# Output tile summed into yy, the output layer read right behind the scaled add

### What does this kernel compute?

```python
# x: [16, 2048, 1024]
h = layernorm(x)
q, k, v = h @ WQ.T, h @ WK.T, h @ WV.T
scores = where(tril(q @ k.T / 32) == 0, -inf, ...)
x = x + layernorm(softmax(scores) @ v)            # attention half
h = layernorm(x); h = h * rsqrt(mean(h * h) + 1e-6)
s = 127 / clip(max(abs(h)), 1e-5)
hq = clip(round(h * s), -128, 127) / s            # row by row
x = x + layernorm(hq @ (w_int8 * scale).T + bias) # output layer
```

### What was edited?

The sum goes into `yy` and is stored from there. GpSimd issues the residual load of the tile two on right behind its sum and ahead of the store. `ep_d` waits until the store of the tile before has landed, in place of the sum, since it overwrites `yy`. One semaphore counts the stores. `ep_d` moves to right behind `ep_b`, and `ep_e` behind `ep_bs`; on ScalarE `finish` moves ahead of `stat_3` and of the exponentials of turns with more than one score piece. The loads of the next sequence that overwrite `xc` or `yy` have their waits changed to match.

```diff
@@ -168,7 +168,7 @@
 
     q_in = [nc.alloc_semaphore(f"q_in{i}") for i in range(2)]
     xr_in = [nc.alloc_semaphore(f"xr_in{i}") for i in range(2)]
-    o_out = [nc.alloc_semaphore(f"o_out{i}") for i in range(2)]
+    o_out = nc.alloc_semaphore("o_out")
     v_max = nc.alloc_semaphore("v_max")
     a_exp = nc.alloc_semaphore("a_exp")
     a_ph = nc.alloc_semaphore("a_ph")
@@ -340,10 +340,8 @@
             if n >= (2 * EC + 3 if s else EC + 3):
                 wait_full(SY, "KG", s, (n - 3) // EC, (n - 3) % EC)
             elif s:
-                slot = h_slot[s, n]
                 wait_full(SY, "AV", s - 1, NCH - 1, 1)
-                if slot:
-                    SY.wait_ge(o_out[slot - 1], 16 * s * NCH // 2)
+                SY.wait_ge(g_o, s * NCH)
             ld(hs[h_slot[s, n]].rearrange("p a f c -> p (a f c)"), h_d[n % EC],
                h_in[h_slot[s, n]])
 
@@ -364,7 +362,7 @@
                 else:
                     wait_full(SY, "V", s, (w - 4) // 16, (w - 4) // 8 % 2, 3)
             elif s:
-                SY.wait_ge(g_o, s * NCH)
+                SY.wait_ge(o_out, 16 * s * NCH)
             if s == 0 and w < EC:
                 SY.wait_ge(vs_out[w % 2], 16 * (w // 2 + 1))
             ld(wvs[w % 4].rearrange("p a c -> p (a c)"), wvs_d[w // EC % 2, w % EC],
@@ -602,16 +600,14 @@
                         G.tensor_tensor(ln_c[:, 1], lf_buf(s + 1, 0, c), ln_c[:, 0],
                                         ALU.subtract).then_inc(g_lo, 1)
                 G.wait_ge(a_z, t + 1)
-                G.tensor_tensor(xc[i % 2], xc[i % 2], yy, ALU.add).then_inc(g_o, 1)
+                G.tensor_tensor(yy, xc[i % 2], yy, ALU.add).then_inc(g_o, 1)
                 G.wait_ge(g_o, t + 1)
+                if i + 2 < NCH:
+                    load_xr(s, i + 2)
                 G.dma_start(out=out_d[s, TAU[i] * 128:(TAU[i] + 1) * 128, :],
-                            in_=xc[i % 2]).then_inc(o_out[i % 2], 16)
-                if i + 2 < NCH:
-                    G.wait_ge(o_out[i % 2], 16 * (t // 2 + 1))
-                    load_xr(s, i + 2)
+                            in_=yy).then_inc(o_out, 16)
         SYN = nc.gpsimd
-        for b in range(2):
-            SYN.wait_ge(o_out[b], 16 * NSEQ * NCH // 2)
+        SYN.wait_ge(o_out, 16 * NSEQ * NCH)
 
 
     def pe():
@@ -906,9 +902,11 @@
                     stat_1(s, i - 1)
                 if K == 1:
                     probabilities(s, i + 1)
+                if 0 <= i - 2 < NCH:
+                    finish(s, i - 2)
                 if 0 <= i - 1 < NCH:
                     stat_3(s, i - 1)
-                if K == 2:
+                if K > 1:
                     probabilities(s, i + 1)
                 if nxt and i == NCH - 3:
                     norm(s + 1, 0, 0)
@@ -916,10 +914,6 @@
                     norm(s + 1, 0, 2)
                 if nxt and i == NCH:
                     kg_step(s + 1, 0, 0)
-                if 0 <= i - 2 < NCH:
-                    finish(s, i - 2)
-                if K >= 3:
-                    probabilities(s, i + 1)
                 if nxt and i in (NCH - 3, NCH - 2):
                     norm(s + 1, 0, 1 + 2 * (i - NCH + 3))
                 if nxt and i == NCH:
@@ -1072,7 +1066,7 @@
 
             t, b = s * NCH + i, 32 + 32 * (i % 2)
             if i:
-                V.wait_ge(g_o, t)
+                V.wait_ge(o_out, 16 * t)
             for h in range(2):
                 wait_full(V, "FF", s, i, h)
                 V.scalar_tensor_tensor(yy[:, h * 512:h * 512 + 512], PS[4 + h], col(b + 17),
@@ -1141,53 +1135,35 @@
 
                     score_out(s, i + 1, 0)
                     row_max(s, i + 1)
+                if e2:
+                    ep_d(s, i - 2)
+                if K == 1:
+                    p_lo(s, i + 1)
                 if e1:
                     ep_bs(s, i - 1)
-                if K == 1:
-                    p_lo(s, i + 1)
-                    if e2:
-                        ep_d(s, i - 2)
-                        ep_e(s, i - 2)
-                    if e1:
-                        ep_c(s, i - 1)
-                elif K:
+                if e2:
+                    ep_e(s, i - 2)
+                if K > 1:
 
                     score_out(s, i + 1, 0)
                     if e1:
                         ep_c(s, i - 1)
-                    score_out(s, i + 1, 1)
-                    if e2 and K > 2:
-                        ep_d(s, i - 2)
-                    if K > 3:
-                        score_out(s, i + 1, 2)
-                    if e2 and K > 2:
-                        ep_e(s, i - 2)
-                    if K > 2:
-                        score_out(s, i + 1, K - 1)
+                    for k in range(1, K):
+                        score_out(s, i + 1, k)
                     row_max(s, i + 1)
                     if nxt and i in (NCH - 3, NCH - 2):
                         norm_a(s + 1, 0, 2 * (i - NCH + 3))
-                    if e2 and K == 2:
-                        ep_d(s, i - 2)
                     p_lo(s, i + 1)
-                    if e2 and K == 2:
-                        ep_e(s, i - 2)
                     if nxt and i in (NCH - 3, NCH - 2):
                         norm_a(s + 1, 0, 1 + 2 * (i - NCH + 3))
                 elif nxt and i == NCH:
 
-                    ep_d(s, i - 2)
                     kg_step(s + 1, 0, 0)
-                    ep_e(s, i - 2)
                     ep_c(s, i - 1)
                     kg_step(s + 1, 0, 1)
                     kg_step(s + 1, 0, 2)
-                else:
-                    if e1:
-                        ep_c(s, i - 1)
-                    if e2:
-                        ep_d(s, i - 2)
-                        ep_e(s, i - 2)
+                elif e1:
+                    ep_c(s, i - 1)
 
     sync()
     pool()
```

### What did one profiled run look like?

One profiled execution on the slowest core, in us unless ns is written; L12 is line 12 of the kernel. 1 busy time (PEld: TensorE's weight loads), 2 busy tenths in 40 slices (PEclk: granted clock), 3 DMA queues, 4 the chain that ended last, 5 costly groups with the idle time before them and its releaser, 6 DMA issues.

```text
span 1728.6 us, 21551 instructions; the slowest of 8 cores (1711.8 to 1728.6 us)
## 1 busy us (share of the span) xinstructions
PE 1597.2 (92%) x7552; PEld 735.4 (43%) x7552; DVE 711.4 (41%) x1478; ACT 374.5 (22%) x697; POOL 136.9 (8%) x125
## 2 busy tenths in 40 slices
PE   7989999999999999899558999999999999999972
PEld 3434444444444444344223444444444444444430
DVE  4432222210245656555545222221125565565654
ACT  4433132210202212121322322221110221212211
POOL 0000000000101111010121000000010110101102
PEclk9999999999999999999779999999999999999986
DMA  8597565633425242345462646572342433334221
GB/s 254 151 283 213 158 189 159 180 106 122 127 56 115 66 105 59 101 92 151 121 176 80 166 127 174 155 186 83 123 138 49 108 93 79 81 84 112 75 61 61
DMA packets 230249, 216.88 MB, mean 125 GB/s; under 512 B 177792, under 2 KB 177792, under 8 KB 230144
## 3 DMA queue, kind: packets, MB, share of 16 engines
q1 hardware_dynamic: 220928, 181.96, 39.9%
q0 software_dynamic: 9216, 33.56, 6.0%
HBM read 130.55 MB, written 41.94 MB: 100 GB/s over the span
## 4 chain that ended last, share of the span: by engine, by line
PE 62%; DMA 13%; DVE 11%; issue 7%; ACT 3%; POOL 3%; SPq 0%; DVEq 0%; ACTq 0%; POOLq 0%
PE ps L670 6%; PE ps L671 6%; PE ps L672 6%; PE ps L654 6%; PE ps L655 6%; PE ps L656 6%; DMA xc<-x 5%; DMA out<-xc 4%; PE ps L690 4%; PE ps L688 4%; PE ps L689 4%; PE ps L710 3%; PE ps L712 3%; PE ps L711 3%; POOL xc L605 3%
## 5 line engine op out<-in xcount | busy, mean ns | idle before, releaser
L688 PE MATMUL ps<-kgh,qb 128*128 128x512 bf16 (+3 forms) x640 | 220.0, 348 | 8.4 <-DVE row L992 8.4
L689 PE MATMUL ps<-kgl,qb 128*128 128x512 bf16 (+3 forms) x640 | 219.8, 348 | 0.0
L690 PE MATMUL ps<-kgh,qb 128*128 128x512 bf16 (+3 forms) x640 | 219.6, 348 | 0.0
L710 PE MATMUL ps<-vh,pt 128*128 128x512 bf16 x544 | 207.5, 381 | 8.9 <-DMA pt<-pp 8.9
L724 PE MATMUL ps<-wfb,qt 128*128 128x512 bf16 x512 | 134.5, 423 | 82.4 <-DMA qt<-qn 62.5
L712 PE MATMUL ps<-vh,pt 128*128 128x512 bf16 x544 | 207.5, 382 | 0.0
L711 PE MATMUL ps<-vl,pt 128*128 128x512 bf16 x544 | 207.5, 381 | 0.0
L670 PE MATMUL ps<-wvs,lt 128*128 128x512 bf16 x448 | 169.8, 379 | 1.0 <-DMA wvs<-wv_s 1.0
L671 PE MATMUL ps<-wvs,lt 128*128 128x512 bf16 x448 | 169.8, 379 | 0.0
L672 PE MATMUL ps<-wvs,lt 128*128 128x512 bf16 x448 | 169.8, 379 | 0.0
L963 DVE TENSOR_TENSOR kgl<-ps,kgh 128x512 bf16<-128x512 f32 x64 | 44.1, 691 | 238.6 <-ACT kgh L814 238.6
(11 more groups left out here) (116 smaller groups left out, 2018.8 us busy)
## 6 DMA issues: line engine op xcount, KB each, us to landing
wvs<-wv_s SPq DMA_DIRECT2D x128, 256.0 KB, 3.1
hs<-h_s SPq DMA_DIRECT2D x40, 512.0 KB, 4.0
xc<-x POOLq DMA_DIRECT2D x32, 512.0 KB, 4.9
qb<-q_s SPq DMA_DIRECT2D x32, 512.0 KB, 4.8
out<-xc POOLq DMA_DIRECT2D x32, 512.0 KB, 3.4
xin<-x SPq DMA_DIRECT2D x28, 512.0 KB, 5.0
q_s<-lt SPq DMA_DIRECT2D x28, 512.0 KB, 4.1
wst<-wq SPq DMA_DIRECT2D x8, 512.0 KB, 5.4
```

The source lines that it names most:

```text
L688: T.matmul(ps[:, 0:w], q[:, 0, j], kgh[:, r], start=(j == 0), stop=False)
L689: T.matmul(ps[:, 0:w], q[:, 0, j], kgl[:, r], start=False, stop=False)
L690: t = T.matmul(ps[:, 0:w], q[:, 1, j], kgh[:, r], start=False, stop=(j == EC - 1 and k + 1 < len(ws)))
L710: T.matmul(ps, hi, vh[:, o], start=(b == 0), stop=False)
```

### How long did it take before?

| | |
|---|---|
| time, median of 3 runs | 1727.25 us |
| time of the profiled execution | 1731.33 us |
| its span on the slowest core (the others 1711.8 to 1724.7) | 1728.6 us |
| TensorE matmul busy | 1597.2 us (92%) |
| VectorE busy | 711.4 us (41%) |
| ScalarE busy | 374.5 us (22%) |
| GpSimd busy | 136.9 us (8%) |
| share of the chain that ended last: TensorE, DMA, VectorE | 62%, 13%, 11% |
| on that chain: residual loads into xc, stores from xc, GpSimd's add | 5%, 4%, 3% |
| mean granted TensorE clock | 0.968 to 0.971 |

### What was predicted before the run?

At the sequence ends a loop through the residual tile, not TensorE, was taken to pace the kernel. Savings of 22, 5, 12 and 16 us less about 3 us made 52 us: 1675 us, range 1658 to 1700 us.

### Did it help?

The edit saved 2.6% of the run time.

The kernel takes 1684.22 us (median of 4), against 1728.67 us for the kernel before in the same comparison: a ratio of 0.9737, 95% interval 0.9717 to 0.9756, some 44 us saved.

The account below looks back on a forecast made before the run.

Parts of the forecast that it names:

- a loop through the residual tile paced the sequence ends: Attention's sequence ends: residual load, scaled add, output layer, GpSimd's sum and store pace the kernel; TensorE busy only 61.45 of 100 us.
- the 20 us or so that were estimated: Loop turns near 20 us against some 26 before, below what TensorE needs for most tiles.
- the store on the loop was the point, and the order an addition: Residual loop: the change takes the store off it; moving the output layer's read up takes several more microseconds per turn.
- the 3 us forecast for it: Last turn: taking the store off the loop removes its landing, 2.95 us, and a short issue gap.
- The first sequence's end, 22 us expected in 800 to 900 us: Of 38.6 us idle there, some 22 us come back, since the next sequence's normalisation keeps part of the turn long.
- The bulk of the first sequence, 5 us expected: Ahead of the 800 to 900 us stretch, 5 us come back from shorter stalls.
- The second sequence, 12 + 16 - 3 = 25 us expected: Some 12 us of stalls before the last attention product, some 16 us of last residual waits, against about 3 us delay.
- The 3 us by which the earlier output read was to delay the last quantisation: Second sequence's end: the output read, now earlier, delays the last quantisation by about 3 us.
- The rival, VectorE held until the previous store has landed: VectorE stops at the output read on every tile, TensorE stalls in the bulk: about 1715 us; within 2% had chance 0.16.
- the prediction made an exception: First sequence's end: yy's next writer does not come most of a turn later; GpSimd is also held by the next normalisation.

### Why was the prediction right, and where its steps were not?

**The main cause.** The kernel became 44 us faster (1684.22 against 1728.67 us) because the loop that ran through the residual tile became shorter than TensorE's work per turn. The loop goes from the scaled add through the output layer's read, ScalarE's normalisation and GpSimd's sum to the load of the tile two on. What shortened it enough was the new order, not the new buffers: with the order alone the kernel took 1674.72 us, with the buffers (the sum into yy and the load ahead of the store) alone 1698.07 us. The scaled add stood waiting for residual rows 148.4 us in 26 places before and 30.7 us in 4 after. How much earlier the output layer's read stands shows in VectorE's scaled add and read in a turn near the end, before (core 7):

```profile
1622.28 1.41 DVE L1034 SCALAR_TENSOR_TENSOR xc<-ps,stc,xc 128x512 f32<-128x512 f32 x2 [5.47 <-DMA xc<-x]
1631.72 1.41 DVE L1078 SCALAR_TENSOR_TENSOR yy<-ps,stc,bias_bc 128x512 f32<-128x512 f32 x2
```

and after (core 4):

```profile
1607.66 1.41 DVE L1028 SCALAR_TENSOR_TENSOR xc<-ps,stc,xc 128x512 f32<-128x512 f32 x2 [0.18 <-DVE stc L1024]
1608.99 1.40 DVE L1072 SCALAR_TENSOR_TENSOR yy<-ps,stc,bias_bc 128x512 f32<-128x512 f32 x2
```

The read starts 9.4 us behind the scaled add before and 1.3 us behind it after. Before, ScalarE stood idle for VectorE's statistics of yy ahead of its normalisation (0.73 us in that turn), so there its old place was not what came late; whether VectorE's new order needs ScalarE's was not tried.

**That a loop through the residual tile paced the sequence ends: right.** Turns at the second sequence's end, from scaled add to scaled add, took 25.9, 26.1, 25.7 and 23.8 us on core 4 before, and 24.3, 20.4, 23.4 and 15.6 us after. The first three turns after are no longer the loop's: TensorE was busy for 24.30 of 24.30, 20.14 of 20.40 and 23.30 of 23.30 us in them, and the scaled add waited for no residual rows. Only the last was still paced by the loop, with 0.42 us of waiting for them. So the loop itself had come down to 15.6 us, below the 20 us or so that were estimated; the conclusion, a loop shorter than TensorE's work, stood.

**That the store on the loop was the point, and the order an addition: wrong way round.** The prediction opened with the store and let the earlier read take "several more microseconds". The new order is the larger part (54 us alone against 30 us). The last full turn, 23.8 us before, takes 18.7 us with the order alone and 15.6 us with both, so the store was worth about the 3 us forecast for it. But 18.7 us was short enough already. With the order changed, the rest of the change is a loss of some 10 us, and the loss is the early load: with the sum and store kept in yy and the residual load put back behind the store's landing, the kernel took 1675.92 and 1676.12 us.

**What the prediction had no term for: the early load meets the output layer's transpose.** In the new order GpSimd's sum ends at almost the moment when VectorE has quantised the next tile. Load and store of 512 KB each go out, and about a microsecond later the transpose that TensorE's output layer waits for. These are DMA issues of the kernel after on SyncE and GpSimd, core 4, in one such turn:

```profile
1500.21 2.14 SPq L419 DMA_TRANSPOSE qt<-qn  x1
```

```profile
1498.86 0.57 POOL L582 DMA_DIRECT2D xc<-x  x1 [0.56 <-POOL yy L603]
1499.42 0.78 POOL L607 DMA_DIRECT2D out<-yy  x1
```

The chain of the same kernel shows what it cost there, and the slower product behind the wait (at 1406.20 us, behind a wait of 0.60 us, the same product took 3.61 us):

```profile
1500.21 5.76 DMA qt<-qn
1506.23 5.30 PE ps L720 x16
```

The transpose's median landing rose from 3.1 to 5.6 us. TensorE then waits for it behind short attention products, 2.85 us in this turn, and the product behind the wait is slow because the granted clock was 0.55 over its first 3.8 us (between 1.2 and 2.4 GHz, near the lower level), where it was 1.00 in the product at 1406.20 us. On core 4 the three waits for this input in the second sequence's bulk (0.60, 2.85 and 0.26 us) and the 1.7 us more of this product make 5.4 us; the stretch is 5.4 us longer than with the order alone, on the average of the cores. With the load held until the transpose has landed, the median is 3.1 us again, the stretch from first to last score 378.7 us in place of 384.2, and the kernel takes 1673.78 us. The Trainium skill, DMA: Bandwidth & Descriptors, Issuing engines are not separate DMA queues, says that transfers started by different engines run on the same 16 DMA engines and interleave. This trace agrees: SyncE issues the transpose, GpSimd the load and the store, and the landing grew by 2.5 us.

**The first sequence's end, 22 us expected in 800 to 900 us: too large.** From the last score to the last output product the gain was 5.7 us. Two stalls of TensorE stood there before (15.42 and 16.55 us on core 4), and two longer ones stand there after:

```profile
854.19 5.48 PE L720 MATMUL ps<-wfb,qt 128*128 128x512 bf16 x16 [18.45 <-DMA qt<-qn]
892.24 3.15 PE L720 MATMUL ps<-wfb,qt 128*128 128x512 bf16 x7 [21.54 <-DMA qt<-qn]
```

The prediction named the normalisation of the next sequence's first rows as the reason for caution, and it weighed more than was allowed for. GpSimd works in order, and in its program two subtractions of that normalisation, which wait for ScalarE, stand ahead of the sum. ScalarE's last step on yy and what GpSimd did behind it, in the first long turn, core 4 after:

```profile
801.54 1.24 ACT L850 ACTIVATE yy<-yy,stc 128x1024 f32<-128x1024 f32 x1 [1.59 <-DVE stc L1086]
```

```profile
813.40 2.12 POOL L600 TENSOR_TENSOR vh<-vh 128x1024 bf16<-128x1024 f32 x1 [30.34 <-ACT vh L805]
...
818.82 2.35 POOL L603 TENSOR_TENSOR yy<-xc,yy 128x1024 f32<-128x1024 f32 x1
```

The tile yy was ready at 802.8 us and was summed at 818.8 us, 23.8 us behind the scaled add. Before it was 25.2 us, so of the 8 us that the earlier read gives elsewhere 1.4 us came through. The next sequence's transfers matter too. Freed of the store, the residual load went out together with the next sequence's row loads and transposes, and VectorE waited 19.77 us for it on core 4, longer than the 14.63 us before. With those transposes, and what SyncE issues behind them, held until the load had landed, the kernel took 1670.90 and 1670.19 us, and this end 76.1 us in place of 89.1. The turn takes 31.9 us on core 4 with that hold, 43.6 us without it and 39.9 us before; the 23.8 us up to the sum stay.

**The bulk of the first sequence, 5 us expected: too small.** It gave 15.2 us up to the last score, one stall near 820 us (5.72 us on core 7 before), which the prediction had counted with the end, among them. That and the term above nearly cancel: 27 us expected for this sequence, 20.9 us measured.

**The second sequence, 12 + 16 - 3 = 25 us expected: near.** It gave 9.6 us up to the last score and 11.6 us behind it, 21.2 us. The 3 us by which the earlier output read was to delay the last quantisation was mis-sized. VectorE does the last scaled add and then stands at the read until the product before it is done, with the quantisation that TensorE needs next behind it:

```profile
1646.59 1.41 DVE L1028 SCALAR_TENSOR_TENSOR xc<-ps,stc,xc 128x512 f32<-128x512 f32 x2 [0.42 <-DMA xc<-x]
1652.70 0.75 DVE L1072 SCALAR_TENSOR_TENSOR yy<-ps,stc,bias_bc 128x512 f32<-128x512 f32 x1 [4.70 <-PE ps L720]
1654.84 0.75 DVE L1072 SCALAR_TENSOR_TENSOR yy<-ps,stc,bias_bc 128x512 f32<-128x512 f32 x1 [1.39 <-PE ps L720]
...
1659.54 0.75 DVE L1050 TENSOR_SCALAR dd<-xc,stc 128x1024 f32<-128x1024 f32 x1
```

The quantisation starts 13.0 us behind the scaled add (1659.54 - 1646.59) and started 3.2 us behind it before (core 7): 9.8 us later, not 3. From the last scaled add to the end it is 11.2 us longer (39.1 us against 27.9). With the order alone the quantisation starts 6.9 us behind the scaled add, 3.7 us later than before and near the forecast, and with the residual load behind the store's landing 7.1 us (both core 4). So the early load makes the rest: counted from the scaled add before, the last one comes at 15.6 us in place of 18.6, and the quantisation at 28.5 us in place of 25.6. The last scaled add itself came 54 us earlier on the slowest core (1646.59 against 1700.66 us).

**The rival, VectorE held until the previous store has landed: did not happen.** The read into yy waited 1.2 us in all for stores; when the read comes, the store of a turn earlier has landed. At the first sequence's end, where the prediction made an exception, the store took 17.79 us in one turn, but the residual rows came as late, and the read waited 0.19 us more for it.

**The sum.** 52 us were forecast and 44 came; 1675 us against 1684.22 us, inside the stated range. The terms erred in both directions, and it was luck that they nearly cancelled.

### What carries over to other kernels?

When a buffer closes a loop over several engines, time the whole loop and look for work that can stand earlier, and for work that stands in the way, in each in-order engine's program; taking one transfer off the loop is only one way to shorten it. Once the loop is shorter than the bottleneck's own work, a transfer that starts still earlier gains nothing and can collide with one that the bottleneck waits for: list what else is issued in the microsecond around the new start, and hold the transfer with slack back. Test the halves of a compound change alone, since here one half was worth more than the whole.

### What did the runs show of the hardware?

- A transpose of 256 KB (128 x 1024 bfloat16, SBUF to SBUF) lands in 3.1 us with one 512 KB store issued 1.3 us ahead of it, and in 5.6 us with a 512 KB load and a 512 KB store ahead of it, in either order (5.8 us on core 4 with the store first).
- A 512 KB residual load, 4.2 to 4.9 us in the median, took 16.8 us when it went out beside row loads, a 1 MB load and transposes from another engine's queue; the store behind it took 17.79 us. With the transposes and what was queued behind them held until it had landed, no residual load took over 5.8 us on core 4. How the DMA engines share their time between these was not tried.
